# A two-stage float32 block on one core: the order of 64 first-stage and second-stage units, and where one intermediate half is held

### What does this kernel compute?

```python
# x (8, 256, 1024), ids (8,), weight (16, 1024, 1024), up (16, 64, 256), down (16, 256, 64), perm (1024,); all float32
w = weight[ids]
y = einsum('bsi,boi->bso', x, w)                 # the first product, one weight matrix per batch
t = y.reshape(2048, 1024)[:, perm].reshape(2048, 16, 64)
t = einsum('bhd,hdm->bhm', t, up)                # up, per head
t = gelu(t, approximate=False)
t = einsum('bhm,hmd->bhd', t, down)              # down, per head
out = x + t.reshape(2048, 1024)[:, argsort(perm)].reshape(8, 256, 1024)
```

### What does the change do?

All 32 units of the first product now run first. Then come eight groups, each of four up units (eight halves, numbered h = 0 to 7 in a group j) and four down units. Half h takes `ps[h % 4]`; the down results of a group go to `ps[0]` and `ps[1]`. Half 2 is copied by VectorE from PSUM to its place in `hidden`, and ScalarE applies gelu to it there; the other seven go through ScalarE's gelu from PSUM. t_high and t_low run two groups ahead, with t_low in place of `t_raw` (16 buffers, t_hi 8). `hidden` takes the place of the operands of the first product. The late output goes out in 2 KB rows, one scatter per unit.

```diff
-YS, TG, SS, HS, XR = 4, 6, 2, 4, 9
+YS, TG, SS, HS, XR = 4, 16, 8, 4, 10
+GROUP = 4
+GROUPS = NF // GROUP
+PARTS = GROUP * MT
+COPIED = (2,)
+GELU_PLACE = {0: 0, 1: 1, 3: 2, 4: 3, 2: 4, 5: 5, 6: 6, 7: 7}
...
 # down_place
-            return down_bank(f)[:, token_parts(f)[0]]
+            return ps[f % GROUP // 2][:, f % 2, :][:, token_parts(f)[0]]
...
 # scalar
+            def gelu(j, h):
+                act.wait_ge(up_done, PARTS * j + h + 1)
+                place = hidden[:, h // MT, h % MT, :, :]
+                nc.scalar.activation(place, up_banks(h)[:, :, :], ACT.Gelu).then_inc(gelu_done, 1)
+            def gelu_in_place(j, h):
+                act.wait_ge(up_copied, copies_to(j, h))
+                place = hidden[:, h // MT, h % MT, :, :]
+                nc.scalar.activation(place, place, ACT.Gelu).then_inc(gelu_done, 1)
...
+            for j in range(GROUPS):
+                gelu(j, 0)
+                if j == 0:
+                    y_park(NL - 1)
+                gelu(j, 1)
+                gelu(j, 3)
+                gelu(j, 4)
+                gelu_in_place(j, 2)
+                gelu(j, 5)
+                gelu(j, 6)
+                gelu(j, 7)
+                if j + 2 < GROUPS:
+                    for f in range(GROUP * (j + 2), GROUP * (j + 3)):
+                        t_high(f)
...
 # vector
+            def up_copy(j, h):
+                dve.wait_ge(up_done, PARTS * j + h + 1)
+                nc.vector.tensor_copy(hidden[:, h // MT, h % MT, :, :], up_banks(h)[:, :, :]).then_inc(up_copied, 1)
...
+            for j in range(GROUPS):
+                for h in COPIED:
+                    up_copy(j, h)
+                first = GROUP * j
+                if j + 2 >= GROUPS:
+                    for f in range(first, first + GROUP):
+                        add_x(f)
+                else:
+                    add_x(first)
+                    t_low(first + 2 * GROUP)
+                    add_x(first + 1)
+                    t_low(first + 2 * GROUP + 1)
+                    t_low(first + 2 * GROUP + 2)
+                    add_x(first + 2)
+                    t_low(first + 2 * GROUP + 3)
+                    add_x(first + 3)
...
 # tensor: up_unit(f), for each half m
+                    h = MT * (f % GROUP) + m
+                    if h >= BANKS:
+                        up_banks_free(j, h - BANKS)
+                    elif j == 0:
+                        pe.wait_ge(y_summed, OT * (NL - BANKS + h + 1))
+                    elif h < GROUP // 2:
+                        pe.wait_ge(added, GROUP * (j - 1) + 2 * (h + 1))
+                    else:
+                        up_banks_free(j - 1, PARTS - BANKS + h)
...
+            for g in range(PAIR, NL):
+                lora_unit(g)
+            for j in range(GROUPS):
+                for f in range(GROUP * j, GROUP * (j + 1)):
                     up_unit(f)
+                for f in range(GROUP * j, GROUP * (j + 1)):
                     down_unit(f)
```

More of the change, by code:

```diff
@@ L42 @@
 HALF_PIECE = 2
-LAST_PAIR = 1
 APART = 1
@@ L54, with build @@
 WRAW, WS, XS = 4, 2, 2
-YS, TG, SS, HS, XR = 4, 6, 2, 4, 9
[L60 to L65, removed]
+YS, TG, SS, HS, XR = 4, 16, 8, 4, 10
+PAIR, BANKS = 2, 4
+GROUP = 4
[3 more added lines that the diff above has]
+GELU_PLACE = {0: 0, 1: 1, 3: 2, 4: 3, 2: 4, 5: 5, 6: 6, 7: 7}
+UP_UNITS = (16, 17)
 UP_HEADS = FU // len(UP_UNITS)
-UP_AFTER, DOWN_AFTER = 7, 9
+UP_AFTER, DOWN_AFTER = 12, 15
+UP_AT = 8
+T_FROM = 16
 LATE = NF // 2
-LATE_BLOCKS = {3: (0, 1), 4: (2, 3, 4, 5, 6, 7)}
-SPLIT_BLOCKS = (FU - 2, FU - 1)
-def build(nc, x_cols, x_rows, x_late, w, up, down, perm, ids, out_rows, out_late):
+def build(nc, x_cols, x_rows, x_late, w, up, down, perm, ids, out_rows):
     y_rows = nc.dram_tensor("y_rows", [CH * D, TOK], F32, kind="Internal").ap()
@@ L93, in build @@
         idx = sb("idx", [P, CH, FU], I32)
-        idx_late = sb("idx_late", [P, 2, FU], I32)
         w_raw = sb("w_raw", [P, WRAW, KT, OU], F32)
-        w_hi = sb("w_hi", [P, WS, KT, OU], F32R)
-        w_lo = sb("w_lo", [P, WS, KT, OU], F32R)
         x_raw = sb("x_raw", [P, KT, S], F32)
-        x_pair = sb("x_pair", [P, XS, KT, 2, S], F32R)
-        x_hi, x_lo = x_pair[:, :, :, 0, :], x_pair[:, :, :, 1, :]
         up_hi = sb("up_hi", [P, FU, M], F32R)
@@ L107, in build @@
         y_out = sb("y_out", [P, YS, OT, S], F32)
-        t_raw = sb("t_raw", [P, TG, TOK], F32)
         t_hi = sb("t_hi", [P, SS, TOK], F32R)
-        t_lo = sb("t_lo", [P, SS, TOK], F32R)
+        rows = sb("rows", [P, XR, TOK], F32)
+        with ExitStack() as before_split:
+            t_raw = before_split.enter_context(nc.sbuf_tensor("t_raw", [P, TG, TOK], F32))
+        t_lo = sb("t_lo", [P, TG, TOK], F32R)
+        with ExitStack() as first_product:
+            x_pair = first_product.enter_context(nc.sbuf_tensor("x_pair", [P, XS, KT, 2, S], F32R))
+            w_hi = first_product.enter_context(nc.sbuf_tensor("w_hi", [P, WS, KT, OU], F32R))
+            w_lo = first_product.enter_context(nc.sbuf_tensor("w_lo", [P, WS, KT, OU], F32R))
         hidden = sb("hidden", [P, HS, MT, 2, TOK], F32)
-        rows = sb("rows", [P, XR, TOK], F32)
+        x_hi, x_lo = x_pair[:, :, :, 0, :], x_pair[:, :, :, 1, :]
         ones = rows[:, 0, 0:P]
         late_rows = w_raw.rearrange("p w k o -> p (w k o)").rearrange("p (f t) -> p f t", t=2 * TOK)
-        up_raw = hidden[:, 0, :, :, :].rearrange("p m h t -> p (m h t)").rearrange("p (f m) -> p f m", f=FU)
-        ps = [pb(f"ps{i}", [P, 2, TOK]) for i in range(4)]
+        up_raw = t_raw[:, UP_AT:UP_AT + FU * M // TOK, :].rearrange("p s t -> p (s t)").rearrange("p (f m) -> p f m", f=FU)
+        ps = [pb(f"ps{i}", [P, 2, TOK]) for i in range(BANKS)]
         perm_in = sem("perm_in")
@@ L164, in build @@
         up_done = sem("up_done")
+        up_copied = sem("up_copied")
         gelu_done = sem("gelu_done")
@@ L175, in row_place, with up_banks, gelus_to, copies_to @@
             return late_rows[:, f % FU, late_half(f)] if f >= LATE else rows[:, f % XR, :]
[L177 to L200, removed]
-        def y_bank(g, o):
-            q = g // QUAD
-            return ps[2 * ((q + g % QUAD // 2 + (q == LEAD)) % 2) + g % 2][:, o, :].rearrange("p (c s) -> p c s", c=2)
+        def y_bank(g, o):
+            return ps[g % BANKS][:, o, :].rearrange("p (c s) -> p c s", c=2)
+        def up_banks(h):
+            return ps[h % BANKS]
+        def gelus_to(j, h):
+            return PARTS * j + GELU_PLACE[h] + 1
+        def copies_to(j, h):
+            return len(COPIED) * j + COPIED.index(h) + 1
         def token_parts(f):
@@ L212, in down_place @@
             if n == 1:
-                return ps[LAST_PAIR][:, 0, 0:S]
-            return down_bank(f)[:, token_parts(f)[0]]
+                return ps[0][:, 0, 0:S]
+            return ps[f % GROUP // 2][:, f % 2, :][:, token_parts(f)[0]]
         def w_landed(g):
@@ L276, in _ @@
                 nc.gpsimd.tensor_scalar(idx[:, chunk, :], idx[:, 0, :], D * chunk, None, ALU.add).then_inc(idx_ready, 1)
-            for half in range(2):
-                nc.gpsimd.tensor_scalar(idx_late[:, half, :], idx[:, 0, :], 2, half, ALU.mult, ALU.add).then_inc(idx_ready, 1)
-            pool.wait_ge(idx_ready, CH - 1 + 2)
+            pool.wait_ge(idx_ready, CH - 1)
             def rows_of(f):
@@ L289, in gather_t @@
                         pool.wait_ge(y_parked[s], 16 * (LU // YS) * (chunk + 1))
+                if f == UP_AT:
+                    pool.wait_ge(up_lo_done, len(UP_UNITS))
                 if f >= TG:
-                    pool.wait_ge(t_lo_done, f - TG + 1)
+                    pool.wait_ge(up_done, MT * (f - TG + 1))
                 nc.gpsimd.indirect_dma_start(t_raw[:, f % TG, :], None, y_rows[0:D * (chunk + 1), :],
@@ L298, in gather_rows @@
                 nc.gpsimd.indirect_dma_start(row_place(f), None, x_rows, rows_of(f)).then_inc(rows_in[f % XR], 16)
-            def block_rows(b):
-                return bass.IndirectOffsetOnAxis(ap=idx[:, 0, b:b + 1], axis=0)
             def gather_late_rows(b):
@@ L306, in gather_late_rows @@
                 pool.wait_ge(w_lo_done, 2 * (g - PAIR + 1))
-                nc.gpsimd.indirect_dma_start(late_rows[:, b, :], None, x_late, block_rows(b)).then_inc(late_rows_in[b], 16)
+                block_rows = bass.IndirectOffsetOnAxis(ap=idx[:, 0, b:b + 1], axis=0)
+                nc.gpsimd.indirect_dma_start(late_rows[:, b, :], None, x_late, block_rows).then_inc(late_rows_in[b], 16)
             def scatter(f):
                 pool.wait_ge(added, f + 1)
-                nc.gpsimd.indirect_dma_start(out_rows, rows_of(f), row_place(f), None).then_inc(out_written[f % XR], 16)
@@ L313, in scatter_late @@
[L313 to L323, removed]
@@ L325, in gather_t_pair @@
-            def gather_t_pair(p):
-                for f in units(p):
+                written = out_written[f % XR] if f < LATE else late_out_written
```

(197 more changed lines are left out.)

### Where does the old version spend its time?

The page is one execution under the profiler, slowest core; times in us unless marked ns, Lnnn a source line. Parts: engine busy times, 40 slices in busy tenths (PEclk is TensorE's granted clock), DMA queues, the critical chain, the costliest instruction groups (busy, mean ns, idle before and its releaser), DMA issues.

```text
span 295.2 us, 4358 instructions
## 1 busy us (share of the span) xinstructions
PE 289.7 (98%) x1694; PEld 215.7 (73%) x1694; DVE 180.7 (61%) x211; ACT 159.9 (54%) x179; POOL 96.7 (33%) x92
## 2 busy tenths in 40 slices
PE   8999999999999999999999999999999999999994
PEld 7788888888898838887488865888468985444441
DVE  3599778689778455973659636686446623343333
ACT  5555454367764368344584265822853207777750
POOL 3000000048752027630627006702473405222234
PEclk9999999999999999999999999999999999999999
DMA  6999999999998947799476983876752854421335
GB/s 200 344 362 409 420 402 422 417 339 352 378 375 280 405 168 269 247 366 405 138 244 200 357 303 118 312 237 200 251 190 79 293 181 125 122 71 71 144 142 213
DMA packets 23699, 77.87 MB, mean 264 GB/s; under 512 B 2688, under 2 KB 11264, under 8 KB 18816
## 3 DMA queue, kind: packets, MB, share of 16 engines
q1 hardware_dynamic: 7056, 43.39, 39.0%
q0 software_dynamic: 7488, 25.18, 25.0%
q10 hardware_dynamic: 9136, 9.05, 8.9%
HBM read 60.82 MB, written 16.78 MB: 263 GB/s over the span
## 4 chain that ended last, share of the span: by engine, by line
PE 94%; DMA 2%; SPq 1%; POOL 1%; issue 1%; DVE 0%; ACT 0%; POOLq 0%; DVEq 0%
PE ps L637 38%; PE ps L643 19%; PE ps L696 19%; PE ps L672 6%; PE ps L675 5%; PE ps L678 5%; DMA w_raw<-w 2%; PE ps L606 1%; SPq L251 1%; POOL out_late L319 1%; PE ps L611 1%; SPq L223 1%; DVE w_raw L528 0%; ACT w_hi L429 0%; SPq L257 0%
## 5 line engine op out<-in xcount | busy, mean ns | idle before, releaser
L637 PE MATMUL ps<-x_pair,w_hi 128*128 128x512 f32 x480 | 115.1, 392 | 0.0
L637 PEld LDWEIGHTS ps<-x_pair,w_hi 128*128 128x128 f32 x480 | 88.1, 188 | 19.0 <-issue 1.8
L381 ACT ACTIVATE w_hi<-w_raw 128x1024 fp32r<-128x1024 f32 x58 | 58.4, 1058 | 61.9 <-PE ps L643 44.1
L415 ACT ACTIVATE hidden<-ps 128x1024 f32<-128x1024 f32 x64 | 61.6, 1029 | 54.9 <-PE ps L678 46.5
L490 DVE TENSOR_TENSOR w_lo<-w_raw,w_hi 128x1024 fp32r<-128x1024 f32 x60 | 71.0, 1221 | 11.7 <-ACT w_hi L381 11.0
L292 POOL DMA_INDIRECT t_raw<-y_rows,idx x32 | 33.7, 1054 | 114.6 <-DMA y_rows<-y_out 81.7
L643 PEld LDWEIGHTS ps<-x_pair,w_lo 128*128 128x128 f32 x480 | 61.5, 191 | 2.3
L643 PE MATMUL ps<-x_pair,w_lo 128*128 128x256 f32 x480 | 62.2, 283 | 0.0
L696 PE MATMUL ps<-hidden,down_sb 128*64 128x512 f32 (+1 forms) x264 | 57.4, 583 | 0.0
L518 DVE TENSOR_REDUCE y_out<-ps 128x256 f32<-128x512 f32 x64 | 42.9, 687 | 21.9 <-PE ps L643 20.0
L510 DVE TENSOR_TENSOR t_lo<-t_raw,t_hi 128x512 fp32r<-128x512 f32 x32 | 21.7, 695 | 47.8 <-ACT t_hi L405 42.5
(11 more groups left out here) (29 smaller groups left out, 119.6 us busy)
## 6 DMA issues: line engine op xcount, KB each, us to landing
w_raw<-w SPq DMA_DIRECT2D x29, 1024.0 KB
y_rows<-y_out ACTq DMA_DIRECT2D x32, 256.0 KB
x_raw<-x_cols SPq DMA_DIRECT2D x7, 1024.0 KB
w_raw<-w SPq DMA_DIRECT2D x4, 256.0 KB, 4.7
w_raw<-w SPq DMA_DIRECT2D x2, 512.0 KB, 8.1
hidden<-up SPq DMA_DIRECT2D x1, 1024.0 KB, 12.8
down_sb<-down SPq DMA_DIRECT2D x1, 1024.0 KB, 13.5
w_raw<-w SPq DMA_DIRECT2D x2, 384.0 KB, 7.0
```

The source lines that it names most:

```text
L381: nc.scalar.activation(w_hi[:, g % WS, k, :], w_raw[:, g % WRAW, k, :], ACT.Copy).then_inc(w_hi_done, 1)
L415: nc.scalar.activation(hidden[:, f % HS, m, :, :], up_banks(f, m)[:, :, :], ACT.Gelu).then_inc(gelu_done, 1)
L637: nc.tensor.matmul(y_bank(g, o), w_hi[:, ws, k, col], x_pair[:, xs, k, :, :], start=(k == 0), stop=False)
```

### How long did it take before?

| | before |
|---|---|
| median time | 296.39 us |
| profiled execution: time / span | 297.15 / 295.2 us |
| TensorE (PE) busy | 289.7 us, 98% |
| VectorE (DVE) busy | 180.7 us, 61% |
| ScalarE (ACT) busy | 159.9 us, 54% |
| GpSimd (POOL) busy | 96.7 us, 33% |
| granted TensorE clock | 0.998 |
| mean DMA rate | 264 GB/s |

### What happened to the run time?

The kernel now needs 0.6% less time.

The changed kernel takes 294.44 us (median of seven runs, 294.29 to 295.93) against 296.39 us: the ratio is 0.994, interval 0.9922 to 0.9958. It is faster by about 0.6%, where 297.2 us were predicted.

What follows compares the result with a forecast made beforehand. The prediction took TensorE to bound the kernel. From 296.39 us it took off 2.7 for fewer changes of product kind and added 3.6 for new waits: 297.3, rounded to 297.2 us, range 293.6 to 300.0.

Steps and rivals of the forecast that it cites:

- That TensorE sets the time: Whole kernel: TensorE bounds it, busy 289.7 of 295.2 us, and the chain of waits is TensorE at 94%.
- The saving from fewer changes of kind: TensorE's turns to up units (16 to 8, 0.20 us each) and back to the first product (5 to none, 0.22): 2.7 us saved.
- The wait at the head of a group: Second up half waits for the previous group's last add, behind four t_low: near 0.6 us at six groups, 3.6 us lost.
- The fear of a DMA shortage: Weights now come unbroken for all 32 units, so too little DMA could add time; no size given.
- The way to the other side: ScalarE runs its gelu 0.6 us sooner, the adds come in time, only the saving stays: 293.6 us; faster had chance 0.31.

### Why was the prediction wrong?

The prediction was 297.2 us, slower by 0.8; the kernel takes 294.44 us, faster by 1.95. **The main cause of the measured outcome is that TensorE changes less often between kinds of products, and that the new wait gives back only half of what this saves.** With every second group shifted by two PSUM banks, which takes the new wait away, the changed kernel took 292.7 us. That puts the saving at about 3.7 us and what the wait gives back at 294.44 - 292.7 = 1.7 us. The prediction had 2.7 and 3.6 us for these two terms: 1.0 us more saved and 1.9 us less lost are the whole distance from its sum.

**That TensorE sets the time** was right. Apart from the start, every stretch of the changed kernel's chain up to the last products is TensorE's.

**The saving from fewer changes of kind** was right in its mechanism and too small. The prediction counted 16 turns to up units and 5 returns to the first product before, 8 and none after, at 0.20 and 0.22 us: 2.7 us. The price is real. Twelve pairs of 64-row products put one by one between units of the first product lengthened the kernel by 7.9 us, 0.66 us each, where such a pair in a row costs 0.23. The Trainium skill, page "TensorEngine Tiling (Array Packing)", section Key Properties, says that changing the tiling mode drains TensorE; it gives no price. The runs agree that a change costs TensorE time, 0.43 us for there and back; whether that is a drain they do not show. From the first whole unit to the start of the last full-width add, the kernel before took 270.5 us, the changed one without the wait 266.8 us: 3.7 us saved, 1.0 us more than predicted. Most of that lies in the rounds of two up and two down units near the end of the kernel before. These are rows of its chain of waits, and one of its timeline:

```profile
241.77 0.43 PE ps L672 x2
...
249.88 0.40 PE ps L672 x2
...
251.43 3.58 PE ps L696 x16
...
281.21 0.43 PE ps L672 x2
```

```profile
249.78 0.19 PEld L672 LDWEIGHTS ps<-t_hi,up_hi 64*128 64x128 f32 x2 [0.33 <-DVE w_raw L528]
```

Six such rounds (a seventh has four down units) took 281.21 - 241.77 = 39.44 us, and the same work as three groups of four without the wait takes 3 x 12.68 = 38.04. Of these 1.4 us, three up turns explain 0.6, and 0.8 were not in the sum. Half of that is the turn to down units, which the prediction put at nothing: 16 down products took 3.58 us and 32 take 7.02, so a turn costs about 2 x 3.58 - 7.02 = 0.14 us, and 11 such turns became 8, 0.4 us in all. A wait for an add, the 0.40 us pair at 249.88, is another 0.2 us that went away. With these, 2.7 + 0.4 + 0.2 = 3.3 of the 3.7 us are accounted for; the other 0.4 us stay unexplained.

**The wait at the head of a group** is the step that failed. The prediction said that VectorE puts the last add of a group behind four t_low (the low parts of t, which wait for ScalarE's t_high), that it ends at about 14.2 us from the group's start where TensorE wants the bank at 13.7, and that six groups lose 0.6 us each, 3.6 us. Measured is 0.24 us in each of seven groups, 1.7 us. The prediction's own terms do not add up to its 0.6 us: 9.4 us for the first t_high, four t_low of 0.69 and three adds of 0.64 make 14.1, which is 0.4 behind 13.7. Two more errors made up the rest.

First, the durations. The prediction added the lengths of single instructions, 0.65 us for the first t_high and 0.64 to 0.69 for t_low and the adds. Back to back they come closer together. The gelu ended 8.6 us from the group's start, near the predicted 8.7, but the first t_high began 0.14 us before that, and t_low could begin at 9.2 us instead of 9.4. From there the VectorE instructions started 0.60 us apart, and the seven took 4.3 us instead of 4.7. The last add ended at 198.90 - 185.42 = 13.5 us, not 14.2. The Trainium skill, page "ScalarE: Activation LUTs", section "What ACT_TABLE_LOAD costs", says that activations back to back overlap by about 93 ns. Here four t_high took 2.21 us in all, one takes 0.65 and each further one (2.21 - 0.65) / 3 = 0.52, an overlap of about 0.12 us.

Second, what the wait hangs on. The last add started 0.11 us after the last down product of its group, just when the t_low ahead of it let VectorE go. The add at the head of the last group has no t_low ahead of it and started just as late, 0.11 us after its last down product. So the t_low did not set the time of the add; no run moved them. The wait is the short path from that product over a 0.69 us add to the second up half, which TensorE could begin 0.80 us after the group's start, as in the first group, and began after 0.93. So the last group, which the prediction left out because it has no t_low ahead of its adds, loses the same: its second half opens with 0.47 us too. Of the 0.24 us, 0.13 are this later start. The rest is a longer first pair, 0.50 instead of 0.40 us: its weight load starts with it, where without the wait it started 0.23 us ahead. Letting every second group use the other two banks took all seven waits away.

**The fear of a DMA shortage** had no ground. In the changed kernel a unit of the first product took 5.57 us from the third to the last, as before; from 74.05 to 185.42 us its DMA engines were busy at 0.89 and moved 329 GB/s, against 0.79 and 283 GB/s before.

**The copy by VectorE**, which the prediction gave no price, has none: with gelu taking all eight halves from PSUM in their order, the kernel took 294.52 us.

**The way to the other side** that the prediction named was that ScalarE runs its gelu 0.6 us sooner, so that the adds come in time and the kernel takes 293.6 us. The gelu ended about when they were laid out, 8.6 us from the group's start. That 294.44 us lies close to 293.6 is luck: a larger saving less a wait that did not vanish.

What stays open is the head. Its first whole unit began at 18.42 us in the changed kernel and at 19.11 us before, in one execution of each. In five kernels derived from the changed one, with the same head, it began between 18.42 and 18.92 us, so most of the 0.7 us can be chance. The medians of the times differ by 1.95 us, the stretch behind the head by 1.9, so the head isn't needed to explain the result.

### What carries over to other kernels?

Where TensorE is full from end to end, count how often its stream changes the shape of the array's use, and price each change by the first product after it: here 21 changes between the first product and up units, or from down to up, became 8, 11 turns to down units became 8, and grouping units of a kind was worth 3.7 us of 296, of which these counts explain 3.1. For a chain of dependent instructions on another engine, take the distance of starts in a full stretch, not the length of one instruction. Before blaming what stands in a queue, look at whether the last instruction started as soon as its own operand was there. If it did, as the add here, another order of that queue has little to give; here another buffer took the wait away.

### What did the runs show of the hardware that was not expected?

In these runs a pair of 64-row products between full 128-row products costs 0.20 us going in and 0.22 to 0.24 us coming back, together nearly twice the 0.23 us of the pair itself. The wait of TensorE that ended within about 0.1 us of when the product was due does not appear among its waits, and shows only as a longer first pair (0.47 instead of 0.23 us) and as idle time of the weight load.
